# Moving the addition of the carried state in two of four slots, and the order of eight heads on TensorE

### What is the reference?

```python
def _mamba(u, Wi, cw, Alog, dtb, Dp, nw, Wo):
    zxbcdt = u @ Wi
    z, xBC, dt = ...
    xBC = lax.conv_general_dilated(xBC, cw[:, None, :], (1,), [(DCONV - 1, 0)], ...)
    xBC = jax.nn.silu(xBC)
    ...
    def step(h, inp):
        dA_t, dt_t, x_t, B_t, C_t = inp
        h = dA_t[:, :, None, None] * h + (dt_t[:, :, None] * x_t)[..., None] * B_t[:, None, None, :]
        y = jnp.einsum('bhdn,bn->bhd', h, C_t)
        return (h, y)
    h0 = jnp.zeros((b, NH, HD, DS), u.dtype)
    _, ys = lax.scan(step, h0, xs)
    y = ys.transpose(1, 0, 2, 3) + Dp[None, None, :, None] * xh
    y = y.reshape(b, L, DIN) * jax.nn.silu(z)
    y = y * lax.rsqrt(jnp.mean(y * y, -1, keepdims=True) + 1e-05) * nw
    return y @ Wo
```

### What does the change do?

In slots 1 and 2, VectorE adds the carried state of chunk c directly behind the mix of chunk c, instead of at the start of the following slot (2 and 3). In slots 0 and 1 the addition at the start of the slot stays (for chunks 3 and 0). TensorE runs heads 4 to 7, whose results go to the second output bank, ahead of heads 0 to 3, and waits for the carried state only ahead of head 0.

```diff
@@ chunk_out
             mm = nc.tensor
-            pe.wait_ge(S["s_upd"], chunk_no(b, t, c) + 1)
             pe.wait_ge(S["m_ready"], chunk_no(b, t, c) + 1)
-            for h in range(HEADS):
+            for h in (4, 5, 6, 7, 0, 1, 2, 3):
                 q = h % 4
+                if h == 0:
+                    pe.wait_ge(S["s_upd"], chunk_no(b, t, c) + 1)
                 mm.matmul(ps[32 * q:32 * q + 32, 512 * (B_Y + h // 4):512 * (B_Y + h // 4) + CHUNK],
@@ dve_body
             for c in range(CPT):
                 tb, cb = lagged(t, c, 1)
-                carry_state(dve, b, tb, cb)
+                if c < 2:
+                    carry_state(dve, b, tb, cb)
                 if c == 1:
                     scale_out(dve, b, t - 2)
...
                 mix_chunk(dve, b, t, c)
+                if c in (1, 2):
+                    carry_state(dve, b, t, c)
                 if c == 2:
                     join_edges(dve, b, t + 1)
```

### What did one profiled run look like?

One profiled execution on the slowest core, in us unless ns is written; L12 is line 12 of the kernel. 1 busy time (PEld: TensorE's weight loads), 2 busy tenths in 40 slices (PEclk: granted clock), 3 DMA queues, 4 the chain that ended last, 5 costly groups with the idle time before them and its releaser, 6 DMA issues. The chain is left out here.

```text
span 6411.0 us, 130647 instructions
## 1 busy us (share of the span) xinstructions
PE 5390.8 (84%) x37772; PEld 2673.3 (42%) x37772; DVE 4972.9 (78%) x8167; ACT 4624.6 (72%) x6259; POOL 3689.7 (58%) x5632
## 2 busy tenths in 40 slices
PE   3888878888788887888878888788887888878887
PEld 1444434444344443444434444344443444334443
DVE  3887768876788767887678876788767887678876
ACT  2887748877488765887658885688756877478784
POOL 3666626666366654666546665466744666446664
PEclk8999989999899998999989999899998999989998
DMA  1112111121111111121111211112111121111211
GB/s 50 39 38 51 32 58 35 39 51 39 52 38 37 48 41 51 38 50 37 39 50 38 51 36 40 49 39 50 35 51 41 38 50 36 46 44 37 52 35 57
DMA packets 265920, 278.52 MB, mean 43 GB/s; under 512 B 78470, under 2 KB 230838, under 8 KB 264118
## 3 DMA queue, kind: packets, MB, share of 16 engines
q1 hardware_dynamic: 265142, 269.45, 15.3%
HBM read 199.51 MB, written 36.18 MB: 37 GB/s over the span
## 5 line engine op out<-in xcount | busy, mean ns | idle before, releaser
L1162 DVE SCALAR_TENSOR_TENSOR arena<-ps,taps,arena 128x512 f32<-128x512 f32 x2304 | 1720.3, 747 | 107.8 <-ACT arena L897 52.6
L1110 DVE SCALAR_TENSOR_TENSOR arena<-ps,gm 128x1024 f32<-128x1024 f32 x1024 | 1247.6, 1218 | 325.1 <-ACT ps L819 304.0
L1357 POOL TENSOR_TENSOR gm<-xbg,const 128x128 f32<-128x128 f32 x1024 | 468.4, 457 | 1387.9 <-ACT xbg L813 1387.3
L682 PE MATMUL ps<-arena,xbg 128*32 128x128 f32 x16384 | 688.6, 288 | 537.5 <-DVE st L1100 510.9
L1348 POOL TENSOR_TENSOR ygt<-ygt,y 128x256 f32<-128x256 f32 x1024 | 746.4, 729 | 683.8 <-DVE y L1131 675.0
L819 ACT ACTIVATE ps<-ps 128x1024 f32<-128x1024 f32 x1024 | 1038.1, 1014 | 89.6 <-PE ps L662 89.0
L813 ACT ACTIVATE xbg<-ps 128x448 f32<-128x448 f32 x1024 | 556.3, 543 | 624.8 <-PE ps L651 610.8
L1350 POOL TENSOR_TENSOR ygt<-ygt,gate 128x256 f32<-128x256 f32 x1024 | 873.5, 853 | 80.3
L682 PEld LDWEIGHTS ps<-arena,xbg 128*32 128x32 f32 x16384 | 398.4, 112 | 843.9 <-DVE st L1100 842.2
L897 ACT ACTIVATE arena<-ps,taps 128x512 f32<-128x512 f32 x768 | 519.4, 676 | 278.7 <-PE ps L629 278.3
L1360 POOL TENSOR_TENSOR xw<-xbg,wtab 128x256 f32<-128x256 f32 x1024 | 631.9, 617 | 0.0
(11 more groups left out here) (161 smaller groups left out, 10217.2 us busy)
## 6 DMA issues: line engine op xcount, KB each, us to landing
ecs<-ecs_d SPq DMA_DIRECT2D x2056, 64.0 KB, 2.3
csr<-cs_d SPq DMA_DIRECT2D x2056, 3.0 KB
c_low<-xs SPq DMA_DIRECT2D x256, 128.0 KB, 2.2
xp<-in_x_dram SPq DMA_DIRECT2D x9, 2048.0 KB, 13.1
arena<-in_x_dram SPq DMA_DIRECT2D x8, 2048.0 KB, 7.5
out_dram<-arena SPq DMA_DIRECT2D x32, 512.0 KB, 2.8
csl<-cb_d SPq DMA_DIRECT2D x514, 12.0 KB
ecs_d<-xs SPq DMA_DIRECT2D x9, 512.0 KB, 2.6
```

Source lines behind the costliest of these rows:

```text
L682: mm.matmul(ps[32 * q:32 * q + 32, 512 * (B_Y + h // 4):512 * (B_Y + h // 4) + CHUNK], buf(xbg, c, 448)[:, HEAD * h:HEAD * h + HEAD], mix[ ...
L1110: nc.vector.scalar_tensor_tensor(mix[:, c % 2], decay.rearrange("p (h t) -> p h t", h=HEADS), HUGE, buf(gm, c, CHUNK).unsqueeze(1).broadca ...
L1162: nc.vector.scalar_tensor_tensor(acc, bank(B_X[j]), tap_weight(i, j, k), acc, ALU.mult, ALU.add)\
```

### What were the times without the change?

| | |
|---|---|
| median of 3 runs | 6398.82 us (6380.56 to 6424.08) |
| profiled execution, time / span | 6413.12 us / 6411.0 us |
| mean granted TensorE clock | 0.932 |
| busy: TensorE, VectorE, ScalarE, GpSimd | 84%, 78%, 72%, 58% |

### Faster or slower?

Change in run time: -1.1%.

The changed kernel takes 6327.59 us (median of 4 runs, 6323.88 to 6331.55), beside 6401.99 us of the kernel before (median of 4 runs, 6380.56 to 6424.08): a ratio of 0.9886, 95% interval 0.9862 to 0.9910. The profiled execution has a span of 6326.5 us, and TensorE's mean granted clock rose from 0.932 to 0.950.

A forecast was written before the change was run, and what follows sets the result against it. No engine bounds a whole tile; the slots form a ring of VectorE's mix, TensorE's new state, VectorE's addition and TensorE's output. 6399 - 140 + 33 = about 6290 us, 6190 to 6420 eight times in ten.

The forecast's parts named there:

- the earlier start: Slot 2 to 3: the addition behind the mix releases TensorE's heads and the work behind them about 1.4 us earlier; 140 us gained.
- the copy as a limit: Next tile's first transposes: they also wait for ScalarE's copy, so only half of VectorE's waits was counted, 140 us.
- half: Share of VectorE's 276.1 us of waits for the new part of the state counted as gained: 140 us.
- The wait that it priced: Next slot 0: VectorE waits 2.32 us for chunk 3's new part of the state, one of 190 waits, 276.1 us together.
- Tiles with the 3 x 3 taps: Where the taps fill slot 3, VectorE is busy when TensorE's work comes earlier and gains little; no separate size given.
- The forecast cost: Slot 1: the moved addition waits some 0.13 us for the new part of chunk 1's state, 33 us over 256 tiles.
- The join: Slot 2: the 0.29 us addition stands ahead of the join, whose end GpSimd's product sets; a later start costs nothing.
- The rival: Slots 2 and 3: join, SiLU, copy and mix move by 0.29 us, 74 us; 6505 us; slower by over 1%: 0.11.

### Why was the prediction right in its time and wrong in its reason?

A tile is 512 tokens in four slots (0 to 3), each with one chunk of 128. VectorE's "mix" (the decays of a chunk) stands once in every slot, so the stretches from mix to mix add up to the tile. TensorE's "heads" make the output of the previous chunk, and a product for a sum of squares follows them in slot 3. In half of the tiles VectorE has taps of a 3 x 3 convolution in slot 3. A low-clock tile is one in which the sum of squares took over 1.3 us; counts are of 240 tiles, 30 in each of eight images.

**The main cause.** The kernel became 1.1% faster because TensorE's clock hardly ever falls in slot 3 any more. Before, TensorE idled there ahead of the heads of chunk 2 (1.40 us in one tile), waiting for the addition of the state that stood behind a join and a tap; in 94 of 240 tiles the granted clock then fell from 1.00 to 0.50 (2.4 to 1.2 GHz), for some 3 us in that tile, the sum of squares took about 2 instead of 1.13 us, and the tile was 1.4 to 1.55 us longer than one at the full clock. With the addition behind its mix, 2 such tiles are left, and the stretch from the mix of slot 3 to the next mix is 0.41 us shorter in tiles with 3 x 3 taps and 0.40 us in those without, 98 us over 240 tiles; all 240 tiles together became 87 us shorter. Five useless products in that gap, with every addition and the order of the heads left as before, give that stretch the same times (4.82 and 5.00 us, beside 4.80 and 5.08 after the change and 5.22 and 5.48 before): no low-clock tile, 6314.2 us, ratio 0.9869 (0.9838 to 0.9900). With the whole change and the heads held back by a wait, there were 163 low-clock tiles and the kernel took 6481.96 us, ratio 1.0115.

**The step that failed: the earlier start.** The prediction took the 1.4 us by which the heads are released as the gain, through the work behind them, and counted half of the 276.1 us that VectorE waits for TensorE's new part of the state, 140 us. The heads did start that much earlier (1.59 us behind the start of their mix instead of 3.05), but that by itself brought nothing: with the addition of slot 2 moved alone, tiles in which the clock fell nowhere took 20.58 us with taps, beside 20.52 before, and 20.09 beside 19.97 without (the eight tiles discussed below left out). The next tile's transposes cannot start before ScalarE has copied the last ones; TensorE now waits 226.3 us for that copy, where it waited 510.9 us for the addition before. And the mix of slot 3 waits for ScalarE's exponential, 517.4 us over all mixes where it was 304.0, and comes no earlier (6.385 us behind the mix of slot 2 with taps, 6.388 before). The prediction named the copy as a limit and then guessed "half".

The wait that it priced was the clock's for the most part. Of the 276.1 us, 241.5 stand at the start of slot 0, and 181.3 of these in tiles whose sum of squares had run at the lower clock; the 2.32 us that the prediction read is one of them. That wait fell by 92 us in all with the change, and at the start of slot 0 from 241.5 to 113.9 us; with the useless products, which start nothing earlier, it fell there to 123.2. The row that the prediction left out was the sum of squares at 2.07 us, with a clock of 0.50 beside it.

So it is luck that the forecast 6290 us, with its range of 6190 to 6420, holds the measured 6327.59 us: the gain of 74 us shows where the prediction looked for it, in VectorE's wait at the start of slot 0, but it came by the clock, which the prediction did not have.

**Tiles with the 3 x 3 taps.** The prediction expected little there, since VectorE is busy in slot 3. They gained as much as the others (0.41 us), because a TensorE at half its clock is late enough to make even a busy VectorE wait: before, it waited for the new part of the state at the start of slot 0 for 48.8 us in the 42 low-clock tiles with taps, and for 0.5 us in the 86 others.

**The order of the heads.** The prediction gave it nothing of its own. By itself it took the kernel to 6326.61 us, ratio 0.9890 (0.9859 to 0.9921), as much as the whole change and by another path: it left 68 of the 94 low-clock tiles, and took 0.17 us from the stretch between the mixes of slots 0 and 1 in tiles with taps, by letting half of the heads of chunk 3 run before their state is there. Useless products and new order together took 6275.76 us, ratio 0.9802, beside 0.9869 for the products alone, so the order has a gain beside that of the clock.

**Why the whole change is not the sum.** Beside the new order alone, the two moved additions took another 56 us from the stretch between slot 3 and slot 0, and lost 42 us in the other three stretches and 19 us in the first and last tiles of the images. Moving only the addition of slot 2 closed the gap (no low-clock tile) and yet gave 0.9951 (0.9936 to 0.9966). Where the addition is moved, TensorE is through early and idles ahead of the transposes instead; products filling the gap in place cause no such wait (3.8 us for the copy). In some tiles the clock falls behind that new idle time. One of them, after the change (the transposes, then the projection of the next slot 0):

```profile
1866.58 0.44 PE L647 MATMUL ps<-const,xs 128*128 128x128 f32 x2 [1.18 <-ACT xbg L814]
...
1871.70 3.76 PE L604 MATMUL ps<-ygt,wo 128*128 128x512 f32 x4
```

That projection takes 1.98 us at the full clock. Tiles 18 and 30 of each image left out, 17 tiles after the change spent over 0.5 us at the lower clock between the mix of slot 3 and the next mix without being low-clock tiles, 24 with the addition of slot 2 alone, and none before or with the useless products. Of the 17, 14 are among the 78 tiles with a pause of 1.1 to 1.2 us ahead of the transposes and 3 among the 87 with 0.8 us, and in each the clock fell 1.3 to 2.7 us after the transposes had started. The gap was in part moved, not closed. In tiles in which the clock fell nowhere, moving the addition and filling the gap come out alike (20.58 and 20.56 us with taps, 20.09 and 20.03 without).

The eight tiles that follow the issue of the load of the next image (tile 18 of each image) also became longer, from 23.34 to 25.23 us, 15 us in all; TensorE's wait for a copied operand (128 KB) in these tiles rose by as much, from 12.2 to 27.2 us. With the useless products, where nothing was moved, they took 26.10 us. Why that copy comes late there was not tested.

**Slot 1.** The forecast cost, a wait of 0.13 us and 33 us in all, is there at 0.07 to 0.09 us, 19 us. But with that addition put back the changed kernel took 6329.77 us, ratio 0.9888: the cost is paid back by something that the runs did not single out.

**The join.** The rival was that the join of the convolution's edges, and with it SiLU and the mix of slot 3, would move by the addition's 0.29 us, to 6505 us (its terms add up to 6506). It did not come true: the stretch from the mix of slot 2 to that of slot 3 stayed at 6.388 and 6.385 us with taps, and grew from 6.260 to 6.318 us without. The join of nine elements a row shrank from 558 to 385 ns on average: it started later and ended where it had ended, with GpSimd's product (3008.26 and 3008.29 us before, 2974.64 and 2974.67 after). The Trainium skill, on the page "SBUF — State Buffer", section "Who interferes with whom", says that a VectorE instruction with two inputs in SBUF contends with a GpSimd instruction that reads SBUF, and that one of them blocks; the trace agrees by those ends.

### What carries over to other kernels?

Before a wait on TensorE is priced by its own length, look at what the same products cost behind it: two durations of one instruction group, with granted clocks of 1.00 and 0.50, mean that the gap can cost more than itself, and a mean over the run (0.932 here) hides it. To learn whether a gain comes from the clock or from an earlier start, fill the gap with products that nobody reads and leave all else in place. And a gap that is closed by starting work earlier may open again ahead of the next thing that TensorE waits for; here filling it in place gave more (0.9869) than moving the addition alone (0.9951).

### What did the runs show of the hardware?

Pauses of about 1.4 us, on an engine that is busy for 84% of the span, were enough to be followed by the lower clock in many tiles: before the change, 65 of the 156 tiles whose pause ahead of the heads was 1.4 us, and none of the 24 with 0.5 us; 94 of 240 in all. So the same pause is followed by the lower clock in some tiles and not in others. With the heads held back by a wait, it was 163 of 240, though the pause ahead of them was 1.16 us on average, beside 1.31 before. In the tile with the pause of 1.40 us whose rows are printed, the fall came at the end of the heads, about 1 us after TensorE was busy again, and the lower clock lasted about 3 us; over the 94 tiles the fall came between 0.6 us before the start of the heads and 1.6 us after it. The Trainium skill, on the page "TensorE: Matmul & The Clock Gate", section "A second HAM failure mode: psum-queue depth-cycling", tells of a kernel whose short idle times between groups of products made the clock swing between its two levels; these traces agree, with 0.50 and 1.00 as the two levels.

Extra work made the kernel faster: 1280 useless products (five in each of 256 tiles) took 82 us off.
